# A two-layer graph network: which part of the ranking and of h is prepared ahead of the edge loop, and at which half steps the rest and the counts are done

**Profile.** The page is one execution under the profiler, slowest core; times in us unless marked ns, Lnnn a source line. Parts: engine busy times, 40 slices in busy tenths (PEclk is TensorE's granted clock), DMA queues, the critical chain, the costliest instruction groups (busy, mean ns, idle before and its releaser), DMA issues. The chain is left out here.

```text
span 1369.6 us, 27977 instructions
## 1 busy us (share of the span) xinstructions
PE 1155.7 (84%) x8980; PEld 938.9 (69%) x9072; DVE 1182.4 (86%) x2186; ACT 917.4 (67%) x2210; POOL 873.8 (64%) x945
## 2 busy tenths in 40 slices
PE   5786787798899977899978999999999595888995
PEld 4543455457778756788766877777777494888995
DVE  7798976649899978899978999999998668999976
ACT  2564675568788987698977888788877134544523
POOL 3377777777777777777777777777777501334511
PEclk9697998899999999999999999999999898879998
DMA  8232342266899478899698988999898785678761
GB/s 258 76 98 82 87 132 80 78 161 173 236 258 255 155 232 220 233 252 244 193 270 225 280 237 231 245 286 239 246 260 222 198 227 174 202 232 268 267 212 38
DMA packets 246565, 276.09 MB, mean 202 GB/s; under 512 B 35079, under 2 KB 194470, under 8 KB 243078
## 3 DMA queue, kind: packets, MB, share of 16 engines
q1 hardware_dynamic: 197762, 183.84, 45.7%
q0 software_dynamic: 25792, 53.29, 12.3%
q10 hardware_dynamic: 22852, 37.02, 12.3%
HBM read 162.85 MB, written 111.20 MB: 200 GB/s over the span
## 5 line engine op out<-in xcount | busy, mean ns | idle before, releaser
L1977 POOL DMA_INDIRECT edge_rows<-x_rows,pos x806 | 778.8, 966 | 250.5 <-issue 229.5
L1475 ACT ACTIVATE h_edge<-ps_wh,w_col 128x128 f32<-128x128 f32 x808 | 229.3, 367 | 105.9 <-PE ps_wh L1276 98.8
L1320 PEld LDWEIGHTS ps_d<-back_one,back 128*128 128x128 f32 x1914 | 232.1, 193 | 61.4 <-issue 57.8
L1320 PE MATMUL ps_d<-back_one,back 128*128 128x128 f32 x1914 | 241.2, 278 | 4.7 <-DVE agg_t L1794 4.2
L1283 PE MATMUL ps_wh<-wf,filt 128*128 128x128 f32 x1616 | 233.5, 289 | 0.6 <-DVE filt L1577 0.5
L1269 PE MATMUL ps_v<-f_t,wf 128*128 128x512 f32 x400 | 223.1, 641 | 0.0
L1581 DVE TENSOR_TENSOR x_rows<-ps_wh,h_edge 128x512 f32<-128x512 f32 x202 | 137.9, 683 | 86.2 <-DMA edge_rows<-x_rows,pos 45.3
L1283 PEld LDWEIGHTS ps_wh<-wf,filt 128*128 128x128 f32 x1616 | 204.1, 198 | 2.6 <-DVE filt L1577 2.6
L1112 PE MATMUL ps_wh<-yard 128*128 128x150 bf16 x1575 | 138.0, 233 | 61.6 <-DVE yard L1102 39.8
L1112 PEld LDWEIGHTS ps_wh<-yard 128*128 128x128 bf16 x1575 | 108.7, 100 | 107.1 <-DVE yard L1102 84.3
L2470 PE MATMUL ps_wh<-loan,yard 128*126 128x129 f32 x1250 | 154.5, 288 | 26.0 <-DVE yard L2756 15.3
(11 more groups left out here) (354 smaller groups left out, 1423.6 us busy)
## 6 DMA issues: line engine op xcount, KB each, us to landing
c_tab<-yard SPq DMA_DIRECT2D x25, 1575.0 KB
yard<-c_tab SPq DMA_DIRECT2D x25, 1575.0 KB, 6.7
dst_bc<-dst ACTq DMA_DIRECT2D x99, 252.0 KB
back<-edge_rows SPq DMA_DIRECT2D x42, 516.0 KB, 9.3
edge_rows<-x_rows,pos POOLq DMA_INDIRECT x806
back<-edge_rows SPq DMA_DIRECT2D x48, 258.0 KB, 5.1
m_tab<-yard SPq DMA_DIRECT2D x25, 393.8 KB
mask_room<-m_tab SPq DMA_DIRECT2D x5, 1968.8 KB, 12.9
```

The lines of the kernel that those rows point to most:

```text
L1320: mm = nc.tensor.matmul(acc(c), back_rows(n)[:, k0 + t, 0:D], back_one[:, m % 2, o + t, :], start=t == 0, stop=t == k1 - k0 - 1, skip_grou ...
L1475: copy = nc.scalar.activation(h_edge[:, j, q, :], ps_wh[:, bank, 1, q * D:(q + 1) * D], ACT.Copy, scale=w_col[:, t(q)])
L1977: return pool.indirect_dma_start(table[s], bass.IndirectOffsetOnAxis(places_here, 0), rows, None)
```

**Starting point.**

- time, median of 3: 1375.3 us (1372.75 to 1376.11)
- the profiled execution: its own time: 1371.59 us
- its span: 1369.6 us
- mean granted TensorE clock: 0.93
- VectorE (DVE) busy: 1182.4 us, 86%
- TensorE (PE) busy: 1155.7 us, 84%
- ScalarE (ACT) busy: 917.4 us, 67%
- GpSimd (POOL) busy: 873.8 us, 64%

**Reference program.**

```python
# x: (3125, 128); src, dst: (103125,), sorted by dst; edge_attr: (103125, 20)
h = x @ W_in + b_in
Wij = ssp(edge_attr @ Wf1 + bf1) @ Wf2 + bf2          # ssp: softplus less ln 2
x_ij = h[dst] * Wij * edge_weight[:, None]
agg = segment_sum(x_ij, src, 3125)
x = layernorm(x + ssp(agg @ Wo1 + bo1) @ Wo2 + bo2)
# then h_neigh = segment_sum(h_msg[s] * softmax_over_edges(e), d), and
x = layernorm(x + leaky_relu(x + h_neigh + (x * h_neigh) @ W2 + b2, 0.2))
```

**Change tried.** The preparation ranks the first 256 tiles (`TA`) instead of 808, makes the first 640 rows of h instead of 3200, and places the first part. The first 12 groups are bounded to windows in those rows (`NEAR`). The other masks, counts, scans and positions, h in five chunks of four blocks, the zeros of the tables and most constants move into half steps 0 to 20. Their buffers lie in `back`, which is held from the start. Parts of the ranking behind tile 128 are done two per half step from k = 14. The steps of the later stages begin later: edge ranges at 36 instead of 24, counts at 60 instead of 51, and the 175 groups of counts are spread by weights instead of evenly.

```diff
+TA = 2 * P
+LB = 4
+NL = (NB - CB) // LB
+NEAR_ROWS = CN
+NEAR = 12
+RANK_REST = 14
...
+        back = held("back", [P, BR, KM, RW])
...
             def _(sp):
-                sp.dma_start(x_t[:], a["x_t"]).then_inc(x_in, 16)
                 last = slice(NG - 1, NG)
                 sp.dma_start(dst_in_rows[0:NG - 1, :], dst_rows[0:NG - 1, :]).then_inc(range_in, 16)
...
+                sp.dma_start(x_near[:], a["x_t"][:, 0:CN]).then_inc(x_in, 16)
...
+                sp.dma_start(x_late, a["x_t"][:, CN:NP]).then_inc(x_in, 16)
                 sp.wait_ge(cf_back, 32)
...
+                near = slice(0, TA)
-                for w in range(NB):
-                    ins = nc.vector.tensor_scalar(win1[:, w, :], hi_bf[:], float(w), None, ALU.is_equal)
-                rank_link(ins)
+                rank_link(window_masks(0, NB, near))
...
+                link(nc.vector.scalar_tensor_tensor(span[:, 0:NEAR], lo_row[:, 0:NEAR], float(2 * WN - 1 - NEAR_ROWS),
+                                                    span[:, 0:NEAR], ALU.add, ALU.max))
...
-                first_sums(RB[1], NT)
-                first_parts(RB[1], NT)
-                dve.wait_ge(rank_mm, 5)
-                rank_link(nc.vector.tensor_copy(tot_all[:], ps_d[:, 0, 256:256 + NS * NB]))
+                dve.wait_ge(own_done, OBS[0])
+                own_place(0).then_inc(own_sum, 1)
+                dve.wait_ge(own_sum, 1)
+                place(0).then_inc(pos_put, 1)
...
-            RANK_FROM = 1
-            TABLES_AT = 10
-            R_FROM = 24
-            P_FROM = R_FROM + 17
-            C_FROM = P_FROM + 10
+            RANKS_END = RANK_REST + -(-(len(RANKED) - OBS[1]) // 2)
+            TABLES_AT = RANKS_END + 1
+            R_FROM = (RANKS_END + 2) // 2 * 2 + 2
+            P_FROM = R_FROM + 16
+            C_FROM = P_FROM + 8
             C_LAST = NH - 12
+            COUNT_SHARE = ((C_FROM, 11), (80, 20), (92, 17), (110, 11), (120, 17), (130, 15), (140, 11), (C_LAST, 0))
...
             def groups_before(k):
-                return min(NGR, max(0, k - C_FROM) * NGR // (C_LAST - C_FROM))
+                ahead = [share * (min(max(k, a), b) - a) for (a, share), (b, _) in zip(COUNT_SHARE, COUNT_SHARE[1:])]
+                whole = [share * (b - a) for (a, share), (b, _) in zip(COUNT_SHARE, COUNT_SHARE[1:])]
+                return sum(ahead) * NGR // sum(whole)
...
             def ranked_at(k):
-                return range(max(0, k - RANK_FROM) * 2, min(len(RANKED), max(0, k - RANK_FROM + 1) * 2))
+                if k < RANK_REST:
+                    return range(k - 1, k) if 1 <= k <= OBS[1] else range(0)
+                first = OBS[1] + 2 * (k - RANK_REST)
+                return range(min(len(RANKED), first), min(len(RANKED), first + 2))
...
+                def settle(k):                       # VectorE; PE and ACT have their own
+                    if k == 0:
+                        ranked[0] = 11
+                        near_firsts()
+                        far_numbers()
+                    for n in ranked_at(k):
+                        rank_part(n)
+                    if masks_at(k) is not None:      # k = 1 to 4
+                        ins = window_masks(*masks_at(k), far)
...
+                    if chunk_at(k, 2) is not None:   # k = 2, 5, ..., 14
+                        rows_h(chunk_at(k, 2))
+                    if chunk_at(k, 3) is not None:
+                        rest_h(chunk_at(k, 3))
+                    if chunk_at(k, 4) is not None:
+                        last_h(chunk_at(k, 4))
+                    if k == 7:
+                        far_counts()
...
+                    if k == 12:
+                        far_bases()
...
+                    if k == 20:
+                        late_constants()
```

More of the change, by code:

```diff
@@ L90 @@
 TWICE = 8
+TA = 2 * P
+LB = 4
+NL = (NB - CB) // LB
+NCH = 1 + NL
+NEAR_ROWS = CN
+NEAR = 12
+RANK_REST = 14
 def build(nc, a, out):
@@ L267, in build, with plots @@
         sp_log = held("sp_log", [P, 2, HALF])
-        def plots(first):
+        def plots(first, room=yard, words=YARD):
             at = [first]
@@ L303, in build @@
         extra_r = plot([1, 1])
-        h3_end = plot([P, CB, 3 * D], BF16, 2)
+        tile_nt = plot([R2, NT])
+        run_n = plot([R2, NT])
+        first_i = lo_i[0:R2, :]
+        part_i = tile_nt.bitcast(I32)
+        plot, _ = plots(0, back[:, :, :, :].rearrange("p r k d -> p (r k d)"), BR * KM * RW)
+        x_late = plot([P, NL * LB * P])
+        h3_late = plot([P, NL * LB, 3 * D], BF16, 2)
+        h_sum_late = plot([P, LB, D])
+        h_left_late = plot([P, LB, D])
+        b_in_b = plot([P, D])
+        hi_bf = plot([P, NT], BF16, 2)
+        tile_n = plot([P, TB, R2])
+        before_w = plot([NB, 2, 32])
+        ones_col = plot([P, 1], BF16, 2)
+        zero = plot([P, RW])
         X_AT = NB * HG * Q * CR * CB // NB + CQ
@@ L362, in build @@
         win_in = sems("win_in", 2)
+        wrote = sem("wrote")
+        x_in = sem("x_in")
+        consts_in = sem("consts_in")
         f_ones = sem("f_ones")
-        h_end_out = sem("h_end_out")
+        w1x_zero = sem("w1x_zero")
+        pool_made = sem("pool_made")
+        agg_zero = sem("agg_zero")
+        h_mm = sem("h_mm")
+        h_here = sem("h_here")
+        h_hi = sem("h_hi")
+        h_rest = sem("h_rest")
+        h_mid = sem("h_mid")
+        h_lo = sem("h_lo")
+        rk = sem("rk")
+        rank_mm = sem("rank_mm")
+        cf_left_made = sem("cf_left_made")
+        small_mm = sem("small_mm")
         v_done = sem("v_done")
@@ L421, in place, with rank_counts @@
             return nc.vector.tensor_copy(pos[:, t0:t0 + n], pos_f[:, 0:n])
+        row = lambda ap: ap.rearrange("(a n) -> a n", a=1)
+        col = lambda ap: ap.rearrange("(n a) -> n a", a=1)
+        tri25 = before_w[:, :, :].rearrange("p a b -> p (a b)")[:, 0:R2]
+        spare_bank = ps_wh[:, 1, 1, :]
+        def rank_counts(b, at, ones_here):
+            t0, n = tiles_of(b)
+            for w in range(NB):
+                mm = nc.tensor.matmul(at[0:n, w:w + 1], win1[:, w, t0:t0 + n], ones_here, start=True, stop=True)
+            return mm
@@ new lines, in rank_turn, with window_masks, segment_scan @@
+        def rank_turn(b):
+            t0, n = tiles_of(b)
+            return nc.tensor.matmul(ps_d_flat[0:R2, t0:t0 + n], tile_n[0:n, b, :], ident[0:n, 0:n], is_transpose=True)
+        def window_masks(w0, w1, t):
+            for w in range(w0, w1):
+                ins = nc.vector.tensor_scalar(win1[:, w, t], hi_bf[:, t], float(w), None, ALU.is_equal)
+            return ins
+        def segment_scan(s):
+            t = slice(SEG[s], SEG[s + 1])
+            return nc.vector.tensor_tensor_scan(run_n[:, t], tile_nt[:, t], tile_nt[:, t], 0.0, ALU.add, ALU.max)
@@ L428, in tmp @@
                 return prep.enter_context(nc.sbuf_tensor(name, shape, dt))
[L430 to L435, removed]
+            x_near = tmp("x_near", [P, CN])
+            h3_near = tmp("h3", [P, CB, 3 * D], BF16)
+            h_sum = tmp("h_sum", [P, CB, D])
@@ L527, in _ @@
                 sp.dma_start(cf3[0:3, :], cf_parts).then_inc(cf_back, 16)
[L528 to L531, removed]
+                sp.wait_ge(small, 13)
+                firsts = [value(sp, ctrl_near[0:1, i:i + 1], NEAR_ROWS - WN) for i in range(2)]
+                sp.wait_ge(wrote, 16)
                 for i in range(2):
                     sp.dma_start(h_win[:, i, :], h_rows[window(firsts[i], 0), :]).then_inc(win_in[i], 16)
+                sp.dma_start(x_late, a["x_t"][:, CN:NP]).then_inc(x_in, 16)
                 sp.wait_ge(cf_back, 32)
[L536 to L543, removed]
             @block.scalar
@@ L674, in _ @@
-                h_chunk(2)
+                pe.wait_ge(consts_in, 48)
+                pe.wait_ge(f_in[0], 16)
+                hidden_rows(0)
                 pe.wait_ge(rk, 6)
-                tri25 = before_w[:, :, :].rearrange("p a b -> p (a b)")[:, 0:R2]
-                for s in range(NS):
-                    mm = nc.tensor.matmul(ps_d[0:R2, 0, s:s + 1], tri25, run_n[0:NB, SEG[s + 1] - 1:SEG[s + 1]],
-                                          start=True, stop=True)
-                mm.then_inc(rank_mm, 1)
@@ new lines, in _ @@
+                dve.wait_ge(rank_mm, 2)
+                rank_link(nc.vector.tensor_copy(tile_nt[:, near], ps_d[0:R2, 0, near]))
+                rank_link(segment_scan(0))
+                assert ranked[0] == 6
+                dve.wait_ge(cf_ready, 2)
+                dve.wait_ge(cf_left_made, 2)
+                nc.vector.tensor_tensor(cf_left[:], cf_left[:], cf_split[:, 1, 0, :], ALU.subtract).then_inc(cf_left_made, 1)
+                dve.wait_ge(h_mid, 1)
+                dve.wait_ge(h_rest, 1)
@@ L848, in _ @@
-                first_parts(0, RB[1])
+                nc.vector.tensor_scalar(lo_i[:, near], src_col[:, near], P - 1, None, ALU.bitwise_and).then_inc(lo_made, 1)
+                dve.wait_ge(lo_made, 1)
```

(127 more changed lines are left out.)

549 lines of the change are left out of this document (270 added, 279 removed).

**Predicted.** The prediction took GpSimd's scatters to set the edge loop's pace: 1375.3 us, less 25 us for the earlier first scatter, plus 2 us for late early scatters, gives 1352 us, range 1345 to 1365.

**Outcome.** New time over old: 0.9877, so faster.

The changed kernel takes 1357.7 us (median of 4 runs, 1355.98 to 1359.99) against 1374.6 us before, a ratio of 0.9877 (95% interval 0.9865 to 0.9889): 15 to 19 us faster. (1375.3 us was the median of three of the four runs before.) A second set of runs of the same kernel gave 0.9881 (0.9866 to 0.9896). All runs, before and after, are in the fast state.

The account below looks back on a forecast made before the run.

Parts of the forecast that it names:

- an earlier first scatter is a direct gain: Edge loop: GpSimd sets the pace, so an earlier start gains directly, as long as VectorE keeps feeding the loop.
- The new preparation, walked in order: Preparation: VectorE's shortened queue ends at 28 to 29 us, first scatter near 35 us, 25 us earlier.
- The 1.76 us wait for the destination rows: Preparation: this wait leaves VectorE's queue, because the destination rows are now loaded first.
- the masks, put at a third of their 7.08 us: Preparation: about two thirds of the 7.08 us of masks leave VectorE's queue.
- Late early scatters, 2 us charged: First 21 half steps: some 31 us of moved VectorE work lands there; 2 us charged for late scatters.
- the excess of counts at half steps 92 to 110 is absorbed by 20 us of lead: Half steps 92 to 110: VectorE's excess, some 3 to 6 us in sum, should be absorbed by four row buffers.
- VectorE's 47.10 busy us of 51.00: Half steps 92 to 110: VectorE's load before, to which about 0.44 more groups, some 0.7 us, are added each.
- GpSimd's pace is fixed, and that its lag before was late data,: Edge loop before: scatters of 0.96 us with a fixed 0.30 us gap; only some 6 us lost to late data.

Follow-up runs that it names:

- the second profile: The changed kernel as it is, run and profiled again in a later set: 1357.4 us, ratio 0.9881.

**Why the prediction was right, and where its terms were off.**

The forecast was 1352 us, in a range of 1345 to 1365; 1357.7 us was measured. The main cause is the one forecast. Four indirect scatters on GpSimd pace a half step (1.264 us each, 806 of them), VectorE's serial preparation decides when the first can start, and the change brought that start from 60.22 to 32.96 us. Of these 27.3 us, 15.0 were left at the last scatter and 15.4 in the span.

**That an earlier first scatter is a direct gain** was right. With 6.1 us of needless VectorE work put at the preparation's end, the first scatter came 6.4 us later and the last 7.3 us.

**The new preparation, walked in order**, was put at 28 to 29 us with the first scatter near 35, 25 us earlier. It ended with the loop's first one-hot at 28.04 us, as forecast, and the first scatter came 4.92 us behind it, at 32.96: 27.3 us. The term was 2 us too small. It was the shorter VectorE queue, not the order of the loads. The 1.76 us wait for the destination rows went, as forecast, but the prediction overlooked that VectorE then waits for the source column, 2.93 us; loading in the new order alone made the old kernel 2.2 us slower, with a wait of 3.38 us there. And the masks, put at a third of their 7.08 us, still cost 3.48.

**Late early scatters, 2 us charged.** The lag at half step 10 was 2.1 to 2.8 us in all profiled executions with the new preparation, and 0.2 to 0.5 in the four with the old one: 2 us, as charged. By half step 20 the two groups overlap (2.7 to 3.7 and 0.9 to 3.1 us).

**That the excess of counts at half steps 92 to 110 is absorbed by 20 us of lead** was the step that failed, in two places. The prediction took VectorE's 47.10 busy us of 51.00 for 3.9 us to spare over ten half steps. These were the standstill of 4.11 us at the jump between the loop's halves; behind it VectorE was busy for 42.82 of 44.10 us, so the denser counts had next to no room. The four row buffers could hold 20 us, but the lead that was really there was 8.4 us at half step 100 before and 3.0 after. At half step 101 every engine but GpSimd jumps to the second half of the loop, which in these two executions stopped VectorE or PE for more than 4 us. With 8.4 us in hand the scatters lost nothing; with 3.0 us they lost 6.2. Two runs show both halves of this: the denser counts alone made the old kernel 5.6 us slower, lost at the same half steps; and the changed kernel with only 0.95 groups a half step in front of the jump had a lead of 9.9 us, lost 0.1 us there, and took 1353.3 us against 1357.4. Moving the jump to half step 90 moved the loss with it. A long lead is not a sure cure, though: those lighter counts together with scans that read PSUM had a lead of 9.4 us and still lost 2.4 us, since the jump cost 10.1 us of lead in that execution.

**That GpSimd's pace is fixed, and that its lag before was late data,** was wrong as well. Most of the 6.8 us of lag before were long scatters, not waits, at the edge ranges; longer gaps were under 1 us in sum. After, half steps 30 to 60 lost 8.8 us (8.2 in the second profile) in this way. Before, these half steps lost 1.5 us, but the stage lay earlier there and lost 5.0 us between 20 and 60. The long scatters lie beside VectorE instructions that read SBUF alone. For those with two SBUF inputs the runs show the cause: tripling two 2.0 us scans lengthened six scatters and cost 4 us, and with one input from PSUM the scatters beside the scans kept their 0.96 us. For the `tensor_scalar` and the casts it is not shown. The change moved the first compares of the back sums from PSUM to such an input; in the old kernel that edit alone cost 2.3 us (0.7 to 3.7).

So the sum of what the loop took back was put at 2 us and measured 12.2 by half step 200: 2.8 early, 3.8 in the ranges and first back sums, 6.4 in the counts to half step 140, and 0.8 less behind it. That is 10.2 us more than forecast, and the preparation gave 2.3 us more. These two alone would put the time 7.9 us above the forecast. The medians came out 5.7 us above it, because they lie 16.9 us apart and the two profiled executions 15.4, and because the kernel before took 0.7 us less than the sum began with. That the errors of the preparation and of the loop ran against each other was luck.

**Still open:** why the jump costs from 3.6 to 10.1 us of lead, and whether the branch or the numbers read on the way cost it; why the second scatter of half step 106 starts no sooner than 0.35 us behind a write of ScalarE that belongs to the next half step, which makes a gap of up to 2.05 us when the lead is short; and how much of the 3.8 us is chance, since the lag of unchanged stages differs by 2 to 3 us from one execution to another.

**What to carry to other kernels.**

Where a queue of fixed pace bounds a loop, the time at its end is first start plus pace plus waits, so list the start of every step against that pace before and after: the losses show at once and in their places. A buffer depth is not a lead: read from the trace how far ahead the producer really is at the place where work is to be added, above all ahead of a jump that stops the engines that feed the queue. Before a window's idle time is called spare, look at what it consists of: here it was one standstill. A two-input VectorE instruction that is moved beside GpSimd's indirect DMAs should read one input from PSUM where it can.

**What the runs showed of the hardware.**

- A scatter issued by GpSimd beside a VectorE scan with two SBUF inputs ended 0.98 us behind the scan (2.39 us instead of 0.96), and with one input from PSUM it kept its 0.96 us. The two forms of the scan cost VectorE nearly the same: 2.01 us for 896 elements, and 1.21 + 1.00 us in two pieces.
- The Trainium skill, "SBUF — State Buffer", section "Who interferes with whom", says of `tensor_tensor` with both inputs in SBUF that it contends with GpSimd's reads, and also that it did not stall a DMA in an earlier probe. Here the 1.09 us compare of that form lay beside an indirect scatter of 1.67 us; for an indirect scatter the measurement decides.
- At the jump to the loop's second half PE was idle for 3.95 to 10.51 us (twelve profiled executions of fourteen) and VectorE for 1.70 to 5.62 us (thirteen) in rows whose end the trace puts down to no event; the producers lost 3.6 to 10.1 us of lead.
